# A recommendation tower: low parts, gathers, layer-3 work and VectorE's running sums rearranged

### Which function is being tuned?

```python
# x0: (B, 64, 16) looked-up rows; x_vec starts as x0
for W, b in params:                       # three layers, 128 outputs each
    z = jnp.einsum('bhd,bfd->bhfd', x_vec, input)
    x_vec = jnp.einsum('oc,bcd->bod', W, z.reshape(B, h * f, d)) + b[None, :, None]
    outs.append(x_vec.sum(axis=2))
z = jnp.concatenate(outs, axis=1)         # (B, 384)
h = jnp.concatenate([z, dense_ctx], axis=1)
h = jnp.maximum(h @ W_top1 + b_top1, 0.0)
h = jnp.maximum(h @ W_top2 + b_top2, 0.0)
y = h @ W_top3
```

### What does the change do?

- `w1_low`: VectorE makes slices 0 and 1 of 8 after its first products, GpSimd the other six.
- `x1_low` is made from PSUM (`l1_ps` plus bias, minus `x1_high`) instead of from `x1` in SBUF; the next `contract` and `turn_x0` wait for that.
- VectorE keeps four running sums a chunk instead of two, and folds them with one addition more.
- GpSimd and ScalarE take 7 quads of a chunk instead of 6 (4 instead of 3 in chunk 1, 6 instead of 5 in the last).
- Block 2's gathers stand at n = 15 to 22 instead of 16, 18, ... 30; its store and spread are asked for before w2's load. Groups of block 2 stand at 40 to 56 instead of 45 to 57.
- Turned x0 goes to a free part of `l1_ps` for blocks 1 to 3.
- A column of the pair mask rides in `x0d`, so the gram matmul (130 columns instead of 128) also gives layer 2's sums; the `sum_x2` matmuls are gone.
- In the last chunk, the first 32 samples' `layer3` and the MLP parts that don't depend on layers 2 and 3 stand among the quads instead of behind them.

```diff
-POOL_QUADS = [1, 3, 6, 8, 11, 13]
-POOL_QUADS_AT = {0: [], 1: [7, 10, 13], NCHUNKS - 1: [1, 3, 5, 7, 9]}
+POOL_QUADS = [1, 3, 5, 7, 9, 11, 13]
+POOL_QUADS_AT = {0: [], 1: [6, 9, 11, 13], NCHUNKS - 1: [1, 3, 5, 7, 9, 11]}
-L1_AT = [[16, 18, 20, 22, 24], [13, 16, 19, 22, 25], [8, 12, 16, 20, 24]]
-PRODUCT_AHEAD = 4
-X1_AFTER, X0T_AFTER = 2, 4
-FINISH_AT, GRAM_AT = 3, (6, 9)
-RAW_PIECES, SPLIT_SLICES = 4, 8
+L1_AT = [[17, 19, 21, 23, 25], [8, 12, 16, 20, 24], [8, 12, 16, 20, 24]]
+PRODUCT_AHEAD = 3
+X1_AFTER, X0T_AFTER = 2, 5
+FINISH_AT, GRAM_AT = 4, (6, 9)
+RAW_PIECES, SPLIT_SLICES, DVE_SLICES = 4, 8, 2
+L3_AMONG, HID1_AMONG = {5: (0, 4), 7: (4, 8), 9: (8, 12), 11: (12, 16)}, 14
...
-        t_ps = g_ps[:, 1, :]
+        t_ps = [g_ps[:, 1, 0:P]] + [l1_ps[:, COLS:COLS + P]] * (NBLOCKS - 1)
...
-            for n in range(SPLIT_SLICES):
+            for n in range(DVE_SLICES, SPLIT_SLICES):
                 weights_low(n)
-            ahead = {QUADS + 2 * q: (2, 2 * LOOKUPS + q) for q in range(LOOKUPS)}
+            ahead = {QUADS - 1 + q: (2, 2 * LOOKUPS + q) for q in range(LOOKUPS)}
...
+            store_x0(2)
+            spread_x0(2)
...
                 sp.dma_start(w2[:, fields, :], ins["w2"][:, fields, :]).then_inc(w2_in[n], 16)
-            store_x0(2)
-            spread_x0(2)
...
-                nc.vector.tensor_tensor(x1_low[:, c % 2, :], x1[:, :], x1_high[:, c % 2, :].bitcast(F32), ALU.subtract).then_inc(x1_low_ready, 1)
+                nc.vector.scalar_tensor_tensor(x1_low[:, c % 2, :], l1_ps[:, 0:COLS], bias02[:, 0:1], x1_high[:, c % 2, :].bitcast(F32),
+                                               ALU.add, ALU.subtract).then_inc(x1_low_ready, 1)
...
-                    total = sums_dve[:, k % 2, f % 2, :]
-                    if term >= first + 2:
-                        dve.wait_ge(dve_summed, term - 1)
+                    total = sums_dve[:, k % 2, f, :]
+                    if term >= first + QUAD:
+                        dve.wait_ge(dve_summed, term - QUAD + 1)
...
             for g in GROUPS[:NGROUPS]:
                 product(g)
+            for n in range(DVE_SLICES):
+                dve.wait_ge(w_high_ready, n + 1)
+                nc.vector.tensor_tensor(weight_slice(w1_low, n), weight_slice(w1_raw, n), weight_slice(w1_high, n).bitcast(F32),
+                                        ALU.subtract).then_inc(w_low_by_dve, 1)
             low_x1(0)
...
                 if g.first and g.c:
-                    pe.wait_ge(x1_ready, g.c)
+                    pe.wait_ge(x0d_ready, g.c)
+                    pe.wait_ge(x1_low_ready, g.c)
...
                 if c:
-                    pe.wait_ge(gram_copied, 2 * (CHUNKS * c - 1))
+                    pe.wait_ge(x1_low_ready, c + 1)
...
+                if n >= NQUADS - QUADS and n % QUADS in L3_AMONG:
+                    pe.wait_ge(gram_copied, 2 * CHUNKS * (NBLOCKS // 2))
+                    pe.wait_ge(x0d_ready, NBLOCKS)
+                    layer3(0, *L3_AMONG[n % QUADS])
+                if n == NQUADS - QUADS + HID1_AMONG:
...
+                    hidden1(0)
+                    hidden1(3)
                 quad(n)
...
-            layer3(0, 0, 6)
...
-            for e in range(k):
-                sum_x2(e)
             make_gram(k, (0, 1, 2, 3))
-            sum_x2(k).then_inc(sum2_filled, 1)
-            layer3(0, 6, L3_STEPS)
...
-            hidden1(0)
-            hidden1(3)
```

More of the change, by code:

```diff
@@ L28 @@
 CHUNK_SAMPLES = P // EMBED
+PAIR_COLS = 2 * (FIELDS + 1)
 BANK = 512
@@ L152, in dlrm_tower @@
         w1_raw = w2[:, :, :].rearrange("p f o -> p (f o)")
-        consts = sb("consts", [P, P + SET + 2 + 2 + KH2 + CHUNK_SAMPLES])
+        consts = sb("consts", [P, P + SET + 2 + 2 + KH2])
         ident, fold = consts[:, 0:P], consts[:, P:P + SET]
         pair_mask, bias02 = consts[:, P + SET:P + SET + 2], consts[:, P + SET + 2:P + SET + 4]
-        wt3 = consts[:, P + SET + 4:P + SET + 4 + KH2]
-        sample_mask = consts[:, P + SET + 4 + KH2:]
-        bias1 = sb("bias1", [P, 2, MAPS])
+        wt3 = consts[:, P + SET + 4:]
+        bias1 = sb("bias1", [P, QUAD, MAPS])
         bias3_sum = sb("bias3_sum", [P, 1])
@@ L167, in dlrm_tower @@
         x0t = sb("x0t", [P, 2, CHUNKS, FIELDS])
-        x0d = sb("x0d", [P, 2, CHUNKS, 2, FIELDS])
+        x0d = sb("x0d", [P, 2, CHUNKS, 2, FIELDS + 1])
         prod = sb("prod", [P, RING, GROUP_COLS])
@@ L175, in dlrm_tower @@
         scaled = sb("scaled", [P, SCALED, BANK])
-        sums_dve = sb("sums_dve", [P, 2, 2, MAPS])
+        sums_dve = sb("sums_dve", [P, 2, QUAD, MAPS])
         sums_pool = sb("sums_pool", [P, 2, BANK])
         x2t = sb("x2t", [P, NCHUNKS, MAPS])
-        gram = sb("gram", [P, FIELDS, BATCH])
+        gram = sb("gram", [P, FIELDS + 1, BATCH])
+        sums2 = gram[:, FIELDS, :]
         early = gram[:, :, :].rearrange("p f b -> p (f b)")
@@ L185, in dlrm_tower @@
         part3 = sb("part3", [P, NSETS, MAPS])
-        sums = sb("sums", [P, 3, BATCH])
+        sums = sb("sums", [P, 2, BATCH])
         hid1 = sb("hid1", [P, KH1 * BATCH])
@@ L201, in dlrm_tower @@
         x0_ps = [z_ps[:, n, :] for n in range(Z_BANKS)] + [g_ps[:, 0, :]]
-        t_ps = g_ps[:, 1, :]
-        sum2_ps, hid1_ps = z_ps[:, 3, 0:BATCH], z_ps[:, 4, 0:KH1 * BATCH]
+        t_ps = [g_ps[:, 1, 0:P]] + [l1_ps[:, COLS:COLS + P]] * (NBLOCKS - 1)
+        hid1_ps = l1_ps[:, P:P + KH1 * BATCH]
         l3_ps = [l1_ps[:, 0:MAPS], z_ps[:, 0, 0:MAPS]]
         sum3_ps, hid2_ps, y_ps = z_ps[:, 1, 0:BATCH], z_ps[:, 2, 0:KH2 * BATCH], z_ps[0:1, 3, 0:BATCH]
-        last_gram_ps = [g_ps[:, 0, 0:P], g_ps[:, 1, 0:P], z_ps[:, 1, 0:P], z_ps[:, 2, 0:P]]
+        last_gram_ps = [bank[:, 0:PAIR_COLS] for bank in (g_ps[:, 0, :], g_ps[:, 1, :], z_ps[:, 1, :], z_ps[:, 2, :])]
         ids_in, consts_in, bias1_in, rows_ready = sem("ids_in"), sem("consts_in"), sem("bias1_in"), sem("rows_ready")
@@ L219, in dlrm_tower @@
         sel_h_ready, sel_f_ready, x0_spread, x0_copied = sem("sel_h_ready"), sem("sel_f_ready"), sem("x0_spread"), sem("x0_copied")
+        ones_ready, w_low_by_dve = sem("ones_ready"), sem("w_low_by_dve")
         x0t_filled, x0t_ready, x0d_ready = sem("x0t_filled"), sem("x0t_ready"), sem("x0d_ready")
@@ L361, in _ @@
             spread_x0(1)
-            sp.wait_ge(w_low_ready, SPLIT_SLICES)
+            store_x0(2)
+            spread_x0(2)
+            sp.wait_ge(w_low_by_dve, DVE_SLICES)
+            sp.wait_ge(w_low_ready, SPLIT_SLICES - DVE_SLICES)
             sp.wait_ge(quad_done, WHOLE_QUADS)
@@ L391, in _ @@
             nc.vector.tensor_copy(sel_h.rearrange("p (n r) -> p n r", r=FT), ident.unsqueeze(2).to_broadcast([P, P, FT])).then_inc(sel_h_ready, 1)
+            nc.vector.tensor_copy(x0d[:, :, :, :, FIELDS].rearrange("p b s a -> p (b s) a"),
+                                  pair_mask.unsqueeze(1).to_broadcast([P, 2 * CHUNKS, 2])).then_inc(ones_ready, 1)
             dve.wait_ge(w0_in, 16 * 2)
@@ L450, in sum_quad @@
                     term = dve_terms(n) + f
-                    total = sums_dve[:, k % 2, f % 2, :]
-                    if term >= first + 2:
-                        dve.wait_ge(dve_summed, term - 1)
+                    total = sums_dve[:, k % 2, f, :]
+                    if term >= first + QUAD:
+                        dve.wait_ge(dve_summed, term - QUAD + 1)
                     nc.vector.scalar_tensor_tensor(total, quad_bank(n)[:, f * MAPS:(f + 1) * MAPS], scale_of(n, f),
-                                                   total if term >= first + 2 else bias1[:, f, :], ALU.mult, ALU.add).then_inc(dve_summed, 1)
+                                                   total if term >= first + QUAD else bias1[:, f, :], ALU.mult, ALU.add).then_inc(dve_summed, 1)
@@ L457, in finish_x2 @@
             def finish_x2(k):
                 dve.wait_ge(dve_summed, all_terms(k))
-                both = sums_dve[:, k % 2, 0, :], sums_dve[:, k % 2, 1, :]
+                total = sums_dve[:, k % 2, :, :].rearrange("p q o -> p (q o)")
+                nc.vector.tensor_tensor(total[:, 0:2 * MAPS], total[:, 0:2 * MAPS], total[:, 2 * MAPS:], ALU.add).then_inc(chunk_summed, 1)
+                folds = sum(1 if all_steps(e) == all_steps(e - 1) else 2 for e in range(k))
+                dve.wait_ge(chunk_summed, folds + 1)
@@ L460, in finish_x2 @@
                 if all_steps(k) == all_steps(k - 1):
-                    nc.vector.tensor_tensor(x2t[:, k, :], *both, ALU.add).then_inc(x2_ready, 1)
+                    nc.vector.tensor_tensor(x2t[:, k, :], total[:, 0:MAPS], total[:, MAPS:2 * MAPS], ALU.add).then_inc(x2_ready, 1)
                     return
-                nc.vector.tensor_tensor(both[0], *both, ALU.add).then_inc(chunk_summed, 1)
+                nc.vector.tensor_tensor(total[:, 0:MAPS], total[:, 0:MAPS], total[:, MAPS:2 * MAPS], ALU.add).then_inc(chunk_summed, 1)
@@ L464, in finish_x2 @@
                 dve.wait_ge(pool_summed, all_steps(k))
```

(39 more changed lines are left out.)

24 lines of the change are left out of this document (8 added, 16 removed).

### What did one profiled run look like?

The page is one execution under the profiler, slowest core; times in us unless marked ns, Lnnn a source line. Parts: engine busy times, 40 slices in busy tenths (PEclk is TensorE's granted clock), DMA queues, the critical chain, the costliest instruction groups (busy, mean ns, idle before and its releaser), DMA issues.

```text
span 227.6 us, 3163 instructions; the slowest of 8 cores (207.9 to 227.6 us)
## 1 busy us (share of the span) xinstructions
PE 194.1 (85%) x1044; PEld 149.6 (66%) x1044; DVE 153.2 (67%) x459; ACT 73.4 (32%) x212; POOL 98.6 (43%) x89
## 2 busy tenths in 40 slices
PE   2978995604999996996199999999999999998996
PEld 2978972202338873875188778677776878777985
DVE  1051834999999987782459839975787987978000
ACT  4102836200000024355022256544226557650110
POOL 4720589992001234589325245342324536661000
PEclk9997987765788888888668888888888889999995
DMA  5974931640008900115600053000006000000000
GB/s 96 301 231 144 295 128 25 153 123 0 1 0 317 415 14 4 1 21 125 168 1 3 23 178 104 0 0 0 0 0 222 20 0 0 0 0 4 3 3 0
DMA packets 6448, 17.78 MB, mean 78 GB/s; under 512 B 1166, under 2 KB 3215, under 8 KB 5152
## 3 DMA queue, kind: packets, MB, share of 16 engines
q1 hardware_dynamic: 5408, 17.32, 24.3%
q0 software_dynamic: 1024, 0.26, 1.8%
HBM read 17.19 MB, written 0.39 MB: 77 GB/s over the span
## 4 chain that ended last, share of the span: by engine, by line
PE 46%; issue 23%; DVE 10%; DMA 7%; ACT 5%; POOL 3%; another core or an unknown queue 3%; SPq 2%; DVEq 0%; ACTq 0%
PE l_ps L588 9%; DVE sums_dve L454 7%; PE z_ps L610 7%; PE z_ps L603 6%; PE z_ps L614 6%; PE z_ps L611 6%; POOL emb L270 3%; DMA x0f<-x0f_dram 3%; PE z_ps L686 3%; DMA emb<-in_table,table_rows 3%; PE g_ps L634 2%; ACT w_high L497 2%; PE z_ps L660 2%; DVE prod L424 2%
## 5 line engine op out<-in xcount | busy, mean ns | idle before, releaser
L454 DVE SCALAR_TENSOR_TENSOR sums_dve<-z_ps,x0t,sums_dve 128x128 f32<-128x128 f32 x344 | 93.4, 340 | 22.8 <-PE z_ps L614 20.0
L531 ACT ACTIVATE scaled<-z_ps,x0t 128x128 f32<-128x128 f32 x152 | 43.5, 369 | 107.2 <-PE z_ps L614 103.8
L270 POOL DMA_INDIRECT emb<-in_table,table_rows x32 | 31.5, 985 | 54.0 <-DVE sums_dve L454 34.7
L610 PE MATMUL z_ps<-w_high,x_high 128*128 128x512 f32 x112 | 52.6, 469 | 0.0
L611 PE MATMUL z_ps<-w_low,x_high 128*128 128x512 f32 x112 | 47.6, 425 | 0.0
L614 PE MATMUL z_ps<-w_high,x_low 128*128 128x512 f32 x112 | 47.5, 425 | 0.0
L588 PE MATMUL l_ps<-prod,w 128*128 128x256 f32 x144 | 41.6, 444 | 6.9 <-DVE prod L424 6.8
L307 POOL TENSOR_TENSOR sums_pool<-sums_pool,scaled 128x512 f32<-128x512 f32 x24 | 30.8, 1283 | 37.1 <-ACT scaled L531 36.9
L588 PEld LDWEIGHTS l_ps<-prod,w 128*128 128x128 f32 x144 | 31.4, 223 | 15.4 <-issue 8.5
L603 PE MATMUL z_ps<-w,x 128*128 128x512 f32 x32 | 20.3, 807 | 13.8 <-DVE sums_dve L454 10.8
L424 DVE TENSOR_TENSOR prod<-x0h,x0f 128x512 f32<-128x512 f32 (+1 forms) x40 | 21.8, 595 | 11.5 <-DMA x0f<-x0f_dram 6.0
(11 more groups left out here) (61 smaller groups left out, 121.9 us busy)
## 6 DMA issues: line engine op xcount, KB each, us to landing
w<-in_w SPq DMA_DIRECT2D x8, 1024.0 KB, 7.1
x0f<-x0f_dram SPq DMA_DIRECT2D x6, 512.0 KB, 6.9
x0h<-x0h_dram SPq DMA_DIRECT2D x6, 256.0 KB, 7.7
w<-in_w_first SPq DMA_DIRECT2D x1, 1152.0 KB
prod<-in_w_second SPq DMA_DIRECT2D x1, 1024.0 KB
x0f<-in_wt SPq DMA_DIRECT2D x1, 768.0 KB
emb<-in_table,table_rows POOLq DMA_INDIRECT x32
x0h<-in_wt SPq DMA_DIRECT2D x1, 512.0 KB
```

The source lines that it names most:

```text
L270: nc.gpsimd.indirect_dma_start(out=emb[:, q, :], out_offset=None, in_=ins["table"], in_offset=bass.IndirectOffsetOnAxis(ap=table_rows[:, q ...
L454: nc.vector.scalar_tensor_tensor(total, quad_bank(n)[:, f * MAPS:(f + 1) * MAPS], scale_of(n, f), total if term >= first + 2 else bias1[:, ...
L531: made = nc.scalar.mul(scaled[:, at % SCALED, f * MAPS:(f + 1) * MAPS], quad_bank(n)[:, f * MAPS:(f + 1) * MAPS], scale_of(n, f))
L610: nc.tensor.matmul(quad_bank(n), high, quad_weights(w1_high, n), start=True, stop=False)
```

### What were the times without the change?

| | before |
|---|---|
| time, median of 3 | 229.39 us (229.38 to 229.6) |
| profiled execution: time | 229.36 us |
| profiled execution: span of its slowest core | 227.6 us |
| PE busy | 194.1 us, 85% |
| DVE busy | 153.2 us, 67% |
| POOL busy | 98.6 us, 43% |
| ACT busy | 73.4 us, 32% |
| mean granted clock of the slowest core | 0.822 |

### Did it help?

Change in run time: +0.8%.

The changed kernel takes 231.35 us (median of 18 runs, 230.71 to 235.59) against 230.04 us for the kernel before (median of 18, 227.19 to 234.42). The ratio is 1.008, with a 95% interval of 1.005 to 1.0109: it is slower, by about 1.3 us.

What follows compares the result with a forecast made beforehand. The prediction took TensorE to bound the kernel, busy 194.1 of 227.6 us. Gains of 10.8 + 6 + 1 + 3 = 21 us gave about 208.5, plus 1.5 us for the clock: 210 us, range 204.5 to 217.

Steps and rivals of the forecast that it cites:

- 1.5 us for the clock: Whole kernel: ending earlier may leave less of the fast stretch near 1.0 behind 188 us, so 1.5 us were added.
- the extra fold takes that back: VectorE's last quads, 1.13 us each: four sums shorten them a little, and the added fold cancels that.
- The slower case that the prediction named: Each block: waits on x1_low hold PE and a denser PE gets a lower clock, about 232 us; chance of slower 0.02.
- 10.8 us wait: First chunk: PE waits for VectorE's sums behind x1_low, which lasted 15.8 us; all 10.8 us should go.
- 6.3 us wait for block 2's products: TensorE's second wait, hanging on the spread of x0; earlier gathers and w2's load no longer ahead, counted as 6 us.
- 2.3 us wait for the gram copy: TensorE's wait loses its cause, but turned x0 now waits for x1_low; counted as 1 us.
- The tail: Behind the last quad: 2.32 us of layer 3 and 2.07 us of MLP matmuls move among the quads; counted as 3 us.

### Why was the prediction wrong?

The prediction was 210 us, 21 us of gain less 1.5 us for the clock. The kernel takes 231.35 us, against 230.04 us before.

**The main cause.** The changed kernel gains in the first chunk and loses as much behind it. The gain is a wait of TensorE for VectorE's first sums, 10.8 us, which is gone. The loss comes for the most part from where VectorE folds the sums of a chunk into x2t, TensorE's input for the gram matmul: behind quad 4 of the next chunk instead of quad 3 (`FINISH_AT` in the diff). With that constant alone put back, the changed kernel takes 218.44 us where, on the same chip, it takes 231.38 us: 12.9 us. TensorE waits 14.1 us for x2t in the changed kernel, in six waits, and the granted clock falls from 0.81 to 0.50 for up to 6.8 us behind each of the three longest. The late fold is so dear only together with the change to four running sums, which makes the fold one addition longer: with two sums and the late fold the kernel takes 221.8 us, 9.6 us less than the changed one.

**The step that failed.** The prediction looked for waits that would go, and put VectorE's new order at nothing: of it, it said only that "the extra fold takes that back", of the last quads, and it doesn't name the fold's new place. It never counted TensorE's gram matmul at quad 6 against VectorE's queue. From quad 4's end to the gram TensorE has one quad, 0.79 us at a granted clock of 0.81. VectorE has to do quad 4's terms (1.13 us) and three additions (0.41, 0.29 and 0.29 us at their shortest) in that time. This is over 2 us even if nothing collides, and where nothing does, the wait is 1.5 us. The rows for that sum were there: 1.13 us for a quad's terms, 0.30 us an addition. Before, the waits for x2t were next to nothing (total, times, longest):

```profile
PE g_ps L634 <- DVE x2t L466: 0.8, 2, 0.6
```

The slower case that the prediction named had TensorE wait for x1_low and a lower clock throughout. Those waits are real but 3.4 us in all, and the mean clock of the slowest core is 0.818, against 0.822 before.

**What the collision adds.** The prediction used the collision on one side only. It said that x1_low would be free of GpSimd once it read PSUM. It didn't ask which of VectorE's other instructions read SBUF twice. The folds do, and in three chunks of the changed kernel they fall on GpSimd's first two additions of the chunk: up to 1.08 and 1.85 us instead of 0.41 and 0.29 us. By the Trainium skill ("SBUF — State Buffer", section "Who interferes with whom"), a VectorE instruction with two SBUF inputs contends with a GpSimd instruction that reads SBUF, and one with at most one SBUF input, outside the 2-port perf modes, doesn't. The traces agree: 15.78 us against 0.48 us for the same subtraction, and no change in the sums that read PSUM (0.34 us in both kernels).

**The 10.8 us wait, expected to go in full.** The prediction put TensorE's longest wait down to one subtraction of VectorE, x1_low, held for 15.8 us beside GpSimd, and expected both to be gone once x1_low is read from PSUM. This was right, and VectorE's two weight slices fitted in as well (it still idles 4.6 us there). With x1_low made from PSUM alone in the kernel before, the time fell from 230.37 to 219.21 us, 11.2 us. What the prediction missed is that only some cores had the wait, in the profiled execution the odd ones. The even cores ended there at 207.9 to 217.8 us. Removing it can bring the slowest core down to them and no further.

**The other terms, counted as 6, 1 and 3 us, gave next to nothing together.** With the fold put back the changed kernel takes 0.949 of the time before, and with x1_low from PSUM alone the kernel before takes 0.955 (on two chips on which the kernel before takes 230.15 and 230.37 us). On core 0 the first of these two is 10.3 us ahead at the start of chunk 3. It loses 4.2 us in chunks 3 to 5, nothing in chunk 6, and 4.2 us from the start of the last chunk on.

**The 6.3 us wait for block 2's products, counted as 6 us.** It went, and a 4.15 us wait for block 1's products, which core 0 had before, went but for 0.7 us. Which of the moves (gathers, spread, groups) did it wasn't tried one by one. But the new order has small waits of its own. With the fold put back, chunks 3 to 5 take 63.2 us on core 0, against 59.0 us with x1_low from PSUM alone. 5.9 us of the 63.2 are waits, 2.5 for x1_low and 3.4 for products, against 0.4 us.

**The 2.3 us wait for the gram copy, counted as 1 us of gain.** It went, but the new waits for x1_low are 3.4 us, so this term is a loss of 1.1 us.

**The tail, counted as 3 us of gain, is a loss.** On core 0, from the start of the last chunk to the end, the kernel with x1_low from PSUM alone takes 35.3 us, and the changed kernel with the fold put back 39.5 us. Some 4 us of layer 3 and the 2.1 us of MLP matmuls stand in the last chunk now, which became 7.9 us longer; behind it only 3.7 us went. Part of the 4.2 us is the clock, 0.83 against 0.88 in the mean of these stretches. By these numbers 39.5 x 0.83 - 35.3 x 0.88 = 1.7 us would be left at full clock, an estimate. Before, layer 3 and the MLP part came when VectorE had caught up behind the last quad, and TensorE waited 0.6 us there for the last x2t. Now it waits 2.8 us, then 0.8 us for the copy of the gram. This comes from traces, not from a run that changed the tail alone. The prediction also took 1.13 us for each of VectorE's last quads; its row shows that for the very last one, and the five before it follow each other with 0.92 or 0.93 us.

**The 1.5 us for the clock had the right sign.** The kernel with the fold put back ends 13 us earlier, and the step from 0.81 to 1.00 still comes between 188 and 192 us. That is 13 x (1 - 0.81) = 2.5 us at most, an estimate. The prediction left out the other side: behind long waits the clock is at half, before too (0.63 in the mean from 108 to 120 us, at the 6.3 us wait), and a wait that goes gives that back.

**What stays open.** How the tail's part would come out alone, whether the seventh quad of ScalarE and GpSimd is worth anything, and what the products' place one quad closer to their group (`PRODUCT_AHEAD` 3 instead of 4) does, weren't settled.

### What carries over to other kernels?

Where two engines run in a fixed order, count for each value that TensorE asks for how much work stands between the last input and the request on either side. The shift of a 1 us job by one of VectorE's quads cost 12.9 us here, as it was paid in six chunks and the clock fell behind the long waits. When one instruction of VectorE is freed of GpSimd by reading PSUM, list the others that read SBUF twice, and see what GpSimd does when they come. Work that is taken from behind the last quad to shorten the tail can lay a wait bare: TensorE's wait for the last x2t went from 0.6 to 2.8 us.

### What did the runs show of the hardware?

**A run of GpSimd instructions held VectorE until the run ended.** GpSimd's eight subtractions of 2.34 us have no gaps worth the name (0.1 us idle in all). VectorE's x1_low with both inputs in SBUF, 0.42 us long, got in between no two of them: 15.78 us on core 1. A product that began at 46.49 us on core 0, inside the run there, ended with it too. The Trainium skill ("SBUF — State Buffer", section "Summary: rules for kernel authors") has the second one to issue, of such a pair, blocked until the first finishes. Here the trace differs: it was blocked by the one that ran and by all the following ones, and the measurement decides. Which core is hit hangs on less than 1 us: where VectorE began 0.87 us or more ahead of the run it was not held, where it began 0.12 or 0.22 us ahead it was. So a kernel can lose this on half of its cores.

**The granted clock of 0.81 ended at the same time in every kernel that had it.** The stretches below are of the kernel before (core 1), the changed one (core 3), and the changed one with the fold put back (core 1):

```profile
186.00:188.00 2.00, 2.00 (x11) 1.37 (x10) 1.15 (x5) 1.23 (x5) 0.37 (x1) 0.81 0.00 0
192.00:198.00 6.00, 5.84 (x29) 4.56 (x27) 5.66 (x23) 3.78 (x15) 4.20 (x5) 1.00 0.00 0
```

```profile
177.00:186.00 9.00, 5.74 (x21) 4.26 (x20) 5.94 (x16) 3.42 (x12) 3.23 (x4) 0.70 0.00 1
...
192.00:198.00 6.00, 6.00 (x41) 4.76 (x43) 5.54 (x22) 4.42 (x17) 4.63 (x5) 1.00 0.00 0
```

```profile
186.00:188.00 2.00, 2.00 (x33) 1.61 (x25) 0.90 (x4) 0.00 (x0) 0.93 (x1) 0.81 0.00 0
192.00:198.00 6.00, 5.88 (x60) 4.74 (x53) 3.21 (x12) 2.76 (x9) 3.74 (x4) 1.00 0.01 3
```

(The 0.70 is a mean of 0.81 and a stretch of 0.50.) In each, 0.81 gives way to 1.00 between 188 and 192 us, though TensorE is as busy behind as ahead, and though the kernels are in different chunks. A kernel that is 13 us shorter has 13 us less of the stretch behind that. Two cores of the kernel before, and all cores of the variants timed on the chip where before takes 221.38 us, never were at 0.81 in their profiled executions; they had 1.00 there. The Trainium skill ("TensorE: Matmul & The Clock Gate", section "Seeing it yourself") has a limiter take the whole die to 13/16 once a third core on it starts dense matmuls, and hold it while the load lasts. The level agrees (0.81). The end doesn't: the load goes on and the level is left. Nor was it always the whole die: in the kernel before cores 4 and 5 had it (mean clock 0.827 and 0.816), cores 6 and 7 of the same die didn't (0.926 and 0.911).

**The same kernel is 4% apart on two chips.** The kernel before took 221.38 us on one, where its cores were granted 0.91 to 0.96 in the mean, and 230.15 us on another, where nearly all were granted 0.80 to 0.84.
